# Other positions for the jobs of four engines within the 32 steps of a state-space turn

**Trace summary.** The page is one execution under the profiler, slowest core; times in us unless marked ns, Lnnn a source line. Parts: engine busy times, 40 slices in busy tenths (PEclk is TensorE's granted clock), DMA queues, the critical chain, the costliest instruction groups (busy, mean ns, idle before and its releaser), DMA issues. The chain is left out here.

```text
span 3312.5 us, 54343 instructions
## 1 busy us (share of the span) xinstructions
PE 2899.4 (88%) x16992; PEld 2285.3 (69%) x16992; DVE 2365.5 (71%) x4219; ACT 1768.8 (53%) x3332; POOL 2186.3 (66%) x1405
## 2 busy tenths in 40 slices
PE   5898989989898899988864999998799995999998
PEld 2565656566565665565554999998577774999998
DVE  2888888888889788888883566565466663656564
ACT  3766667656666666666642454453233333545453
POOL 3878888888888878888884555554134434555554
PEclk9999999999999899999976999999899997999999
DMA  4221221112111221112124445452222323544442
GB/s 131 92 104 54 79 70 61 41 67 79 67 52 41 80 71 65 37 66 73 68 84 172 97 119 124 95 126 47 82 83 91 100 70 108 128 91 124 96 120 47
DMA packets 192660, 281.60 MB, mean 85 GB/s; under 512 B 35943, under 2 KB 164622, under 8 KB 184264
## 3 DMA queue, kind: packets, MB, share of 16 engines
q1 hardware_dynamic: 157128, 236.31, 21.6%
q0 software_dynamic: 35328, 42.76, 7.2%
HBM read 197.28 MB, written 94.72 MB: 88 GB/s over the span
## 5 line engine op out<-in xcount | busy, mean ns | idle before, releaser
L605 POOL TENSOR_TENSOR dbu<-du,bb 128x1024 f32<-128x1024 f32 x512 | 1198.0, 2360 | 175.2 <-DVE hs L755 172.1
L755 DVE TENSOR_TENSOR_SCAN hs<-da,dbu 128x1024 f32<-128x1024 f32 x512 | 1147.1, 2277 | 124.4 <-PE yT L855 56.9
L690 ACT ACTIVATE da<-delta 128x512 f32<-128x512 f32 x1024 | 570.9, 594 | 387.3 <-DVE hs L755 374.3
L855 PEld LDWEIGHTS yT<-ident,hs 128*128 128x128 f32 x4096 | 508.7, 151 | 151.4 <-issue 99.2
L855 PE MATMUL yT<-ident,hs 128*128 128x128 f32 x4096 | 563.7, 290 | 25.0 <-DVE hs L755 25.0
L1323 POOL TENSOR_TENSOR ffn_w_lo<-ffn_w,ffn_w_hi 128x512 fp32r<-128x512 f32 x256 | 344.3, 1371 | 176.0 <-ACT ffn_w_hi L1318 171.6
L1369 PE MATMUL ffn_hbank<-ffn_rowsT_hi,ffn_w_hi 128*128 128x320 f32 x1024 | 340.1, 332 | 46.0 <-DVE ffn_hT_lo L1391 43.7
L1403 PE MATMUL ffn_ybank<-ffn_w_hi,ffn_hT_hi 128*128 128x256 f32 x1280 | 364.8, 285 | 0.7 <-DVE ffn_hT_lo L1391 0.7
L1405 PE MATMUL ffn_ybank<-ffn_w_hi,ffn_hT_lo 128*128 128x256 f32 x1280 | 359.4, 281 | 0.0
L1404 PE MATMUL ffn_ybank<-ffn_w_lo,ffn_hT_hi 128*128 128x256 f32 x1280 | 359.2, 281 | 0.0
L1370 PE MATMUL ffn_hbank<-ffn_rowsT_lo,ffn_w_hi 128*128 128x320 f32 x1024 | 320.4, 313 | 0.0
(11 more groups left out here) (237 smaller groups left out, 5288.5 us busy)
## 6 DMA issues: line engine op xcount, KB each, us to landing
bb<-b_rows SPq DMA_DIRECT2D x64, 1024.0 KB, 4.6
ffn_w<-L_ffn_W SPq DMA_DIRECT2D x64, 1024.0 KB, 10.2
slots<-empty SPq DMA_DIRECT2D x40, 530.0 KB, 7.5
ffn_rows<-slots SPq DMA_DIRECT2D x32, 662.5 KB, 5.1
a_x<-x_after_mamba SPq DMA_DIRECT2D x32, 512.0 KB, 5.7
xt<-L_attn_a_x SPq DMA_DIRECT2D x16, 512.0 KB, 4.0
x<-L_attn_a_x SPq DMA_DIRECT2D x16, 512.0 KB, 4.0
x_after_mamba<-x SPq DMA_DIRECT2D x16, 512.0 KB, 2.9
```

The source lines that it names most:

```text
L605: pool.tensor_tensor(dbu[:, s % DEEP], du[:, dt, :].unsqueeze(1).to_broadcast([P, SN, T]), bb[:, q * SN:(q + 1) * SN, :], ALU.mult).then_i ...
L690: ins = act.activation(da[:, s % 2, i, :], delta[:, par, dt, :], ACT.Exp, scale=-float(q * SN + i + 1))
L755: dve.tensor_tensor_scan(flat[0], flat[1], flat[2], 0.0, ALU.mult, ALU.add).then_inc(scanned.sem, 1)
L855: mm = pe.matmul(yT[:, j * P:(j + 1) * P], hs[:, s % DEEP, i, j * P:(j + 1) * P], k.ident[:], start=False, stop=(q == QS - 1 and i == SN - ...
```

**Starting point.**

- device time, median of 3 runs (lowest, highest): 3315.89 us (3310.3, 3319.51)
- device time of the profiled execution: 3314.26 us
- its span: 3312.5 us
- mean granted TensorE clock over the span: 0.946 of full speed
- PE, DVE, ACT, POOL busy over the span: 2899.4, 2365.5, 1768.8, 2186.3 us

**Reference program.**

```python
xz = x @ in_proj_w + in_proj_b                 # x is the layer-normalized input
xc, z = jnp.split(xz, 2, axis=-1)
xc = _silu(causal depthwise convolution of xc, 4 taps, + conv_b)
dBu = xc @ x_proj_w + x_proj_b
delta_s, B, u = jnp.split(dBu, [d_state, 2 * d_state], axis=-1)
delta = jax.nn.softplus(delta_s @ dt_proj_w + dt_proj_b)
A = -jnp.arange(1, d_state + 1, dtype=x.dtype)
deltaA = jnp.exp(delta[..., None] * A)
deltaB_u = delta[..., None] * B[:, :, None, :] * u[..., None]
# over the tokens: h = dA * h + dBu ; y = h.sum(-1)        (16 states, 512 channels)
y = (y + u * D) * _silu(z)
return y @ out_proj_w + out_proj_b
```

**Modification.** The same instructions are issued with the same operands. Other are the steps at which the jobs stand, and with them the order of the banks in the ring and of the counts. On TensorE, GpSimd, ScalarE and VectorE most jobs move by one or two steps, some by up to five; `turn_x`, the scan steps themselves and the number of buffers stay as they were. The diff, with the moves on ScalarE up to step 14, on VectorE up to step 9 and on TensorE up to step 8 left out:

```diff
@@ -247,12 +247,12 @@
 
 
 RING = 3
-RING_JOBS = ("G3", "Z0", "O0", "U2", "T0", "T1", "U3", "I0", "I1", "G0", "O1", "Z1", "I2", "I3", "RT0", "S", "DA0",
-             "DA1", "RT1", "DA2", "DA3", "RL", "G1", "U0", "Z2", "U1", "G2", "RP", "Z3", "-")
-MM_JOBS = ("G3", "Z0", "U2", "T0", "O0", "T1", "U3", "I0", "I1", "G0", "O1", "Z1", "I2", "I3", "RT0", "S", "DA0",
-           "DA1", "RT1", "DA2", "DA3", "RL", "G1", "U0", "Z2", "G2", "U1", "RP", "Z3")
-ACT_JOBS = ("U2", "T0", "T1", "U3", "RT0", "S", "DA0", "DA1", "RT1", "DA2", "DA3", "U0", "U1")
-DVE_JOBS = ("G3", "Z0", "O0", "I0", "I1", "G0", "O1", "Z1", "I2", "I3", "G1", "RL", "Z2", "G2", "RP", "Z3")
+RING_JOBS = ("G3", "Z0", "U2", "T0", "O0", "T1", "U3", "I0", "O1", "I1", "G0", "Z1", "I2", "I3", "S", "RT0", "RT1",
+             "DA0", "DA1", "DA2", "DA3", "G1", "RL", "U0", "Z2", "U1", "G2", "Z3", "RP", "-")
+MM_JOBS = ("G3", "Z0", "U2", "T0", "O0", "T1", "U3", "I0", "I1", "O1", "G0", "Z1", "I2", "I3", "S", "RT0", "RT1",
+           "DA0", "DA1", "DA2", "DA3", "G1", "RL", "U0", "Z2", "U1", "G2", "Z3", "RP")
+ACT_JOBS = ("U2", "T0", "T1", "U3", "S", "RT0", "RT1", "DA0", "DA1", "DA2", "DA3", "U0", "U1")
+DVE_JOBS = ("G3", "Z0", "O0", "I0", "O1", "G0", "I1", "Z1", "I2", "I3", "G1", "RL", "Z2", "G2", "RP", "Z3")
 TANH_JOBS = ("z3", "z0", "x0", "x1", "z1", "x2", "x3", "z2")
 
 
@@ -968,16 +968,17 @@
                     for s in range(STEPS):
                         if has_main(turn):
                             input_step(pool, turn - 1, s)
+                        if s == 17 and has_first(turn + 1):
+                            prompt_rstd(pool, norm, turn + 1)
                         if s == 17 and has_late(turn):
                             prompt_rstd(pool, r.norm, turn - 2)
-                        if s == 21 and has_first(turn + 1):
-                            prompt_rstd(pool, norm, turn + 1)
-                        if s == 27 and has_first(turn):
+                        if s == 26 and has_first(turn):
                             softplus(pool, turn, par, 0)
+                        if s == 28 and has_first(turn):
+                            softplus(pool, turn, par, 1)
                         if s == 29 and has_first(turn):
-                            softplus(pool, turn, par, 1)
                             softplus(pool, turn, par, 2)
-                        if s == 31 and has_first(turn):
+                        if s == 30 and has_first(turn):
                             softplus(pool, turn, par, 3)
                         if 1 <= s < 1 + NT * K and has_late(turn - 1):
                             route_send(pool, r, turn - 3, s - 1)
...
                         if s == 15 and first:
-                            conv_input(act, turn, 3)
+                            tanh_x(act, turn, 2)
+                        if s == 16 and late:
+                            route_apply(act, turn, turn - 2)
                         if s == 17 and first:
-                            tanh_x(act, turn, 2)
-                        if s == 17 and late:
-                            route_apply(act, turn, turn - 2)
-                        if s == 18 and first:
                             tanh_x(act, turn, 3)
-                        if s == 19 and main:
+                        if s == 18 and main:
                             summed_copy(act, turn, row, 1)
+                        if s == 18 and is_turn(turn, 0):
+                            act.wait_ge(loaded, 16 * CONSTS)
+                            act.wait_ge(skip_ready, 1)
+                        if s == 19 and first:
+                            delta_b(act, turn)
                         if s == 19 and late:
                             route_turned(act, turn, 0)
-                        if s == 19 and is_turn(turn, 0):
-                            act.wait_ge(loaded, 16 * CONSTS)
-                            act.wait_ge(skip_ready, 1)
+                            route_turned(act, turn, 1)
                         if s == 20 and first:
-                            delta_b(act, turn)
+                            step_size(act, turn, par, 0)
                         if s == 21 and first:
-                            step_size(act, turn, par, 0)
+                            step_size(act, turn, par, 1)
                         if s == 22 and first:
-                            step_size(act, turn, par, 1)
+                            step_size(act, turn, par, 2)
                             exp_part(act, turn, 0)
-                        if s == 22 and late:
-                            route_turned(act, turn, 1)
+                        if s == 23 and first:
+                            step_size(act, turn, par, 3)
                         if s == 24 and first:
-                            step_size(act, turn, par, 2)
-                            step_size(act, turn, par, 3)
                             exp_part(act, turn, 1)
                             log_part(act, turn)
-                        if s == 26 and has_first(turn + 1):
-                            prompt_apply(act, norm, xt, xt, turn + 1)
+                        if s == 26 and main:
+                            gate_input(act, turn, 2)
                         if s == 27 and main:
                             summed_copy(act, turn, row, 2)
-                        if s == 28 and main:
-                            gate_input(act, turn, 2)
-                        if s == 29 and first:
-                            skip_input(act, turn, turn, 0)
+                        if s == 28 and has_first(turn + 1):
+                            prompt_apply(act, norm, xt, xt, turn + 1)
                         if s == 29 and late:
                             route_exp(act, r, turn - 2)
                         if s == 31 and first:
+                            skip_input(act, turn, turn, 0)
                             skip_input(act, turn, turn, 1)
 
                 turns(act, one_turn)
...
+                        if s == 10 and late:
+                            residual(dve, turn, turn - 2, 1)
+                        if s == 12 and main:
+                            gate(dve, turn, 0)
+                        if s == 12 and first:
                             silu_x(dve, turn, 1)
                         if s == 12 and is_turn(turn, 0):
                             dve.wait_ge(loaded, 16 * CONSTS)
                             dve.tensor_tensor(b_skip[:], b_u[:], d_skip[:], ALU.mult).then_inc(skip_ready, 1)
                         if s == 13 and main:
-                            gate(dve, turn, 0)
-                        if s == 13 and late:
-                            residual(dve, turn, turn - 2, 1)
-                            route_stats(dve, turn, turn - 2)
-                        if s == 15 and main:
                             silu_z(dve, turn, 1)
-                        if s == 16 and first:
-                            silu_x(dve, turn, 2)
-                        if s == 16 and has_first(turn + 1):
+                        if s == 13 and has_first(turn + 1):
                             dve.wait_ge(x_ld.sem, x_ld.at(turn + 1, 16))
                             prompt_stats(dve, norm, xt, turn + 1)
-                        if s == 17 and first:
+                        if s == 13 and late:
+                            route_stats(dve, turn, turn - 2)
+                        if s == 15 and first:
+                            silu_x(dve, turn, 2)
+                        if s == 16 and first:
                             silu_x(dve, turn, 3)
-                        if s == 23 and main:
+                        if s == 22 and main:
                             gate(dve, turn, 1)
                         if s == 23 and late:
                             route_read(dve, turn, turn - 2)
                         if s == 24 and first:
                             step_input(dve, turn, turn, par, 0)
-                        if s == 28 and main:
+                        if s == 26 and main:
                             silu_z(dve, turn, 2)
-                        if s == 31 and first:
+                        if s == 30 and first:
                             step_input(dve, turn, turn, par, 1)
                         if s == 31 and main:
                             gate(dve, turn, 2)
...
-                        if s == 10 and main:
+                        if s == 9 and main:
                             turn_back(pe, turn, row, 0)
-                        if s == 10 and late:
-                            out_proj(pe, turn, 2)
-                            out_proj(pe, turn, 3)
-                        if s == 11 and main:
                             in_proj(pe, turn, 1 - par, "Z1", ND + 1)
                         if s == 11 and first:
                             in_proj(pe, turn, par, "I2", 2)
                             in_proj(pe, turn, par, "I3", 3)
                         if s == 12 and first:
```

(80 more changed lines are left out.)

**Outcome.** Change in run time: -2.6%.

| | before | after |
|---|---|---|
| device time, median (lowest, highest) of 4 runs | 3315.82 us (3310.3, 3319.51) | 3229.00 us (3219.86, 3236.31) |
| span of the profiled execution | 3312.5 us | 3234.5 us |
| mean granted TensorE clock | 0.946 | 0.946 |
| PE, DVE, ACT, POOL busy | 2899.4, 2365.5, 1768.8, 2186.3 us | 2880.0, 2343.9, 1760.0, 2186.3 us |

The ratio is 0.9737, with a 95% interval of 0.9717 to 0.9756: 86.8 us less. It lies in the state-space stage. From the first scan's start to the last one's took 1741.2 - 70.9 = 1670.3 us before. After, by the first and last start in the trace's row of the scans (duration: least/median/most), it took 1659.7 - 75.9 = 1583.8 us, 86.5 us less. (The spans of the two profiled executions differ by 78.0 us: the changed one was the slowest of its four, and the rest of its program took 8.5 us more.)

What follows compares the result with a forecast made beforehand. The prediction held that no single engine fills a turn and short waits between engines cost the time. About 2 us saved, less half a microsecond for new waits, gave 1.5 us x 16 = 24 us, so 3,292 us (3,252 to 3,328).

Steps and rivals of the forecast that it cites:

- No engine fills a turn: State-space stage: turns of about 105.6 us, no single engine fills one; only short waits between engines can be saved.
- GpSimd is late after its root: GpSimd idles 2.58 us, does a square root, is late; VectorE stands 3.99 us for a product; about 2 us expected back.
- TensorE's 4.62 us hole at step 24: ScalarE's four normalizations (2.06 us) precede the sum's copy and TensorE stands 4.62 us; copy put first, nothing counted for the end.
- Half a microsecond off for new waits: Each turn of the state-space stage: half a microsecond taken off the expected saving for new waits.
- The counter-case: TensorE's earlier bank request and scans held 6.6 us: 2 us more each turn, clock lowered, 3,348 us; slower chance 0.22.
- 1.5 us x 16 = 24 us: State-space stage: forecast saving of 1.5 us in each of sixteen turns, giving 3,292 us.

Runs made afterwards that it cites:

- both moves on the kernel before: Kernel before, with routing scores moved on TensorE from step 18 to 19, next row's statistics from 16 to 13, their root from 21 to 17: 3303.88 us.

**Why the time fell by 87 us, and why 3,292 us was forecast.**

The forecast was 3,292 us with 3,252 to 3,328 us around it; 3,229 us was measured. The direction was right, the cause and the size were not. That the time fell at all as forecast was in part luck, for the wait on which the forecast rested was not what it was taken for.

**The main cause.** TensorE adds up each scan step of VectorE's some steps later, and scan 23 may only start when sum 19 is done, as four buffers lie between them. In the kernel before, TensorE did the routing scores (16 small matmuls, 1.9 us) ahead of sum 19 and ahead of turning back the input of VectorE's gate of quarter 1 (the channels of steps 8 to 15). VectorE stood there 3.59 us a turn for the sum and 0.73 for the gate's input, and with what followed, steps 22 and 23 took 12.22 us. The change puts sum 19 and the turning back ahead of the scores, and ScalarE's readings one a step ahead of them: 7.15 us, 5.07 of the 5.41 us that a turn gained. The same place has a second price, the clock. TensorE's granted clock fell to half (1.2 of 2.4 GHz) in step 22 in eight of ten turns before and in none after. In the two turns before without a fall, steps 22 and 23 took 10.08 us, in the others 12.75: by that estimate, 2.93 of the 5.07 us go with the order alone and 2.14 with the falls.

This was shown from both sides. With the scores alone put back ahead of sum 19 and of the turning back in the changed kernel, it took 3,291.7 us, 62.7 us more, and the falls were back. With the block of routing, step-size and turning-back jobs of steps 13 to 24 moved alone in the kernel before, steps 22 and 23 took 8.15 us, and no fall began there in ten turns. With that block put back in the changed kernel (and two more jobs of TensorE) it took 3,364.8 us, 135.8 us more.

**It is not a sum of parts.** The block alone on the kernel before gave only 33.2 us (3,280.5 us); the other moves without it cost 49.0 us (3,364.8 us, against 3,315.8). Together they gave 86.8 us. Two reasons are in the traces. Without the block, TensorE, having caught up, stood 4.2 us a turn at the first routing transpose until ScalarE had normalized its input. With the block but without the other moves, ScalarE was late with its decays for scans 20 and 21 (0.85 us a turn in waits), and a 32-column subtraction of VectorE, held by a product of GpSimd, took 1.17 us, where the changed kernel takes 0.17. With the block and the statistics of the next row the kernel before took 3,282.8 us. Which of the other moves makes up the remaining 54 us (3.64 us a turn) was not tried one by one; by the starts of the scans, steps 9 to 21 gain 1.98 us a turn of it, steps 22 and 23 1.00 (that subtraction) and steps 28 to 31 1.23, while the other steps lose 0.54.

The forecast's points:

- *No engine fills a turn; the loss lies in short waits between engines; the change can only save waits.* Right for 3.80 of the 5.41 us a turn (VectorE's idle time, 14.84 to 11.04 us). The other 1.62 us were busy time, which the forecast took as fixed. 1.0 us of it are small instructions of VectorE that a product of GpSimd had held: the four-column addition of the routing statistics took 1.7 us in every second turn before and 0.17 in all after (that of the other statistics went from 0.17 to 0.77 in every second turn). The rest was not traced to one place.
- *GpSimd is late after its root, VectorE stands 3.99 us for a product, and the statistics at step 13 give 2 us of it back.* This is the step that failed. GpSimd was not late: the product that this scan reads was done 7.4 us before it, and sum 19 0.49 us before it. The name of a product beside this wait came from a later product that happened to end just then. In all ten turns VectorE's wait in front of scan 23, 3.59 us a turn in the mean, was for TensorE's sum. The costliest-groups line of the scans pointed there, between 200 and 1500 us, with 43.3 us of waits for sums against 20.2 for products, and 7.9 of the 20.2 are two such misnamed waits. The statistics moved alone made the kernel before 15.1 us slower.
- *TensorE's 4.62 us hole at step 24 counts nothing.* Right that it was not on the path: TensorE stood as long for that copy after (5.64 us a turn at the first transposes of a quarter, 5.25 before), and the gain came without it. Wrong to look for the clock only there: the fall that mattered was that of step 22, beside the scores, gone after.
- *Half a microsecond off for new waits.* They came, larger: the residual waits 2.22 us a turn at step 3, and the gating of x (`silu_x`), quarter 0, 2.15 us at step 9 (1.30 us at step 10 before); a wait of 1.59 us for an input at step 2 went. Steps 0 to 12 are 2.11 us a turn longer, in part by jobs moved into them, and steps 16 to 21 shorter by 3.09.
- *The counter-case, a bank asked for at step 16 and emptied at 19, 3,348 us.* No such wait stands in the trace after; the six scans of steps 17 to 22 run without a gap. Yet so slow a time is in reach of half the change: 3,364.8 us without the block.

The term 1.5 us x 16 = 24 us should have been 5.41 x 16 = 87 us, and 3.59 of the 5.41 were the wait that was given to the wrong engine.

**What to carry to other kernels.**

In a loop of engines that run a few buffers apart, look at which job stands in front of the one that is waited for, and what that job itself waits for; a small job ahead of a sum can cost more than its length (1.95 us of scores put back cost 4.35 us a turn, with its own wait, the falls of the clock and held instructions of VectorE). Read the releasers over all turns, and before taking a named one for the cause, count which of its results the waiting instruction reads: here the engine named was three results ahead. Where turns of one trace differ in the clock alone, compare them: that gives the price of a fall without a run. Moves of such a schedule do not add: the same move of the statistics cost 15 us, nothing and gained 19 us in three surroundings, so a schedule has to be judged whole.

**What the runs showed of the hardware.**

Small instructions of VectorE between SBUF buffers can last until the instruction that GpSimd is in ends. With the scores put back, a cast of 8 columns ran from 983.40 to 985.77 us; the product of GpSimd, by that trace's timeline, from 983.39 to 985.75:

```profile
983.39 2.36 POOL L605 TENSOR_TENSOR dbu<-du,bb 128x1024 f32<-128x1024 f32 x1
```

In the changed kernel the same cast falls where GpSimd stands for ScalarE's logarithm, and takes 0.17 us:

```profile
1046.02 0.17 DVE L312 CAST r_whichf<-r_which 128x8 f32<-128x8 uint32 x1
...
1047.85 1.26 POOL L611 TENSOR_TENSOR delta<-delta,xc 128x512 f32<-128x512 f32 x1 [2.90 <-ACT xc L674]
```

In nine traces (all but that of both moves on the kernel before; ten turns each), 114 small instructions of L175, L309, L312, L314 and L317 were over 0.3 us longer than their shortest, and each of the 114 ended within 0.1 us of the end of a GpSimd instruction. It cost 1.3 us a turn before, 0.3 after and 2.65 with the scores put back. The scans, with one input in PSUM, run beside GpSimd's products at 2.28 us throughout. The Trainium skill, Advanced Engine Details and Errata, section Mode Summary, says that VectorE's second SBUF port is shared with GpSimd and that two-port VectorE instructions and GpSimd's block each other. The traces fit this, in one direction: VectorE's instructions were held, to the end of the running GpSimd instruction and for up to 2.3 us, and no trace here shows in which mode they ran. 55 of the 114 were additions of a constant and casts, 59 `tensor_tensor` instructions with both inputs in SBUF.
